# Router pieces behind V's copy, first exponentials ahead of the third K, and the second norm's normalisation on VectorE

**Profile.** How to read it: one execution, slowest core, us unless ns; L and a number is a source line. 1 busy time by engine, 2 the same in 40 slices (tenths; PEclk the granted TensorE clock), 3 DMA queues, 4 the chain that set the end, 5 groups by cost and what they waited for, 6 DMA issues and landing times. The chain is left out here.

```text
span 1380.4 us, 30747 instructions
## 1 busy us (share of the span) xinstructions
PE 1164.6 (84%) x9252; PEld 971.9 (70%) x9252; DVE 988.0 (72%) x3637; ACT 859.1 (62%) x2301; POOL 719.0 (52%) x739
## 2 busy tenths in 40 slices
PE   2899999999999999999928999179878887379992
PEld 2677777777777777777727999147665666269992
DVE  6677787877778787777655676638886787646674
ACT  3588878787778878778724555167544555145551
POOL 2676668686776868677433666200120312536562
PEclk9999999999999999999958999679989898689996
DMA  7999995000000000000032222300000000122225
GB/s 236 216 215 217 211 210 99 2 17 2 13 6 5 13 1 17 1 12 8 10 141 68 75 69 63 128 0 1 7 21 7 24 11 17 37 67 73 73 67 187
DMA packets 116462, 91.33 MB, mean 66 GB/s; under 512 B 8859, under 2 KB 105134, under 8 KB 116064
## 3 DMA queue, kind: packets, MB, share of 16 engines
q1 hardware_dynamic: 103360, 67.38, 21.8%
q0 software_dynamic: 9120, 16.94, 3.7%
q10 hardware_dynamic: 3840, 5.27, 1.1%
HBM read 30.08 MB, written 61.37 MB: 66 GB/s over the span
## 5 line engine op out<-in xcount | busy, mean ns | idle before, releaser
L935 ACT ACTIVATE sc<-sc,mx 128x256 f32<-128x256 f32 x512 | 253.8, 500 | 0.4 <-DVE mx L1016 0.4
L1322 POOL DMA_INDIRECT yt<-yo,xt x156 | 163.3, 1047 | 131.8 <-DVE yo L1428 102.3
L1016 DVE CUSTOM_DVE_ANT_0 sc<-ps,masks 128x256 f32<-128x256 f32 x512 | 186.4, 421 | 50.7 <-PE ps L801 50.4
L1143 POOL TENSOR_TENSOR rot<-rot,sin 128x512 f32<-128x512 f32 x128 | 163.4, 1277 | 108.9 <-DVE rot L1024 108.0
L606 POOL DMA_INDIRECT xg<-r_xw,r_slot x128 | 128.2, 1002 | 165.4 <-DVE r_slot L583 133.0
L944 ACT COPY pT<-pt 128x512 f32<-128x512 f32 x256 | 139.5, 589 | 113.3 <-PE pt L810 113.3
L1382 ACT ACTIVATE hT<-ph,b 128x256 f32<-128x256 f32 x312 | 122.5, 476 | 93.9 <-PE ph L1345 93.8
L810 PE MATMUL pt<-ident,sc 128*128 128x128 f32 x1024 | 144.1, 281 | 14.4 <-DVE V L1036 13.0
L810 PEld LDWEIGHTS pt<-ident,sc 128*128 128x128 f32 x1024 | 109.8, 141 | 60.7 <-issue 43.0
L1363 PE MATMUL py<-w2s,hT 128*128 128x128 f32 x1248 | 152.3, 275 | 0.2
L1363 PEld LDWEIGHTS py<-w2s,hT 128*128 128x128 f32 x1248 | 146.2, 192 | 0.8 <-ACT hT L1382 0.8
(11 more groups left out here) (246 smaller groups left out, 2526.6 us busy)
## 6 DMA issues: line engine op xcount, KB each, us to landing
xg<-zeros SPq DMA_DIRECT2D x76, 520.0 KB, 9.7
xt<-xg SPq DMA_DIRECT2D x78, 130.0 KB, 2.1
got<-yt SPq DMA_DIRECT2D x8, 512.0 KB, 9.1
got<-yt ACTq DMA_DIRECT2D x6, 512.0 KB, 8.8
yt<-yo,xt POOLq DMA_INDIRECT x156, 2.3
xg<-r_xw,r_slot POOLq DMA_INDIRECT x128, 2.3
w<-in_w SPq DMA_DIRECT2D x1, 2048.0 KB, 8.5
out_x<-x SPq DMA_DIRECT2D x8, 256.0 KB, 4.8
```

The source lines that it names most:

```text
L935: nc.scalar.activation(sc[:, b, h, :], sc[:, b, h, :], ACT.Exp, scale=-1.0, bias=mx[:, b, h:h + 1], accum_out=ls[:, c % 2, b, h:h + 1]).th ...
L1016: nc.vector.tensor_tensor_reduce(sc[:, b, h, :], ps[:, h, (b % 2) * 2 * P:(b % 2 + 1) * 2 * P], masks[:, 0 if first else 1, :], -float(HD) ...
L1143: ch.mark(nc.gpsimd.tensor_tensor(rot[:, which, :], rot[:, which, :], s.sin[:, pos(v // CHUNKS)], ALU.mult))
L1322: nc.gpsimd.indirect_dma_start(out=s.yt, out_offset=bass.IndirectOffsetOnAxis(ap=xt[:, k, r, HID:HID + 1].bitcast(U32), axis=0), in_=yo[:, ...
```

**Timings so far.**

| what | value |
|---|---|
| time, median of 3 | 1380.97 us (1380.95 to 1381.19) |
| the profiled execution | 1382.15 us, span 1380.4 us |
| busy share: TensorE, VectorE, ScalarE, GpSimd | 84%, 72%, 62%, 52% |
| window stage, 50 to 655 us: busy TensorE, VectorE, ScalarE, GpSimd | 592.6, 473.3, 485.7, 434.1 us; clock 1.00 |
| second norm, 873 to 913.2 us: busy TensorE, VectorE, ScalarE | 8.9, 22.0, 19.1 us; clock 0.50 |
| last sums, 1355 to 1381 us: busy VectorE | 11.6 us |

**Task.**

```python
x = x + window_attention(layernorm(x))   # 16 heads of 64, rotary, band of 128 keys back, softmax
x = x + mixture(layernorm(x))            # 8 experts, top 2, hidden 512, gelu
x = x + full_attention(layernorm(x))     # one head of 128, per sequence of 2048
x = x + mixture(layernorm(x))            # the same experts
```

**Modification.** Five edits. In the window stage the router's `normalise`, `accumulate` and `slots` stand behind the rotation of Q and the copy of V in VectorE's order, no longer ahead of them. At that stage's start ScalarE computes the first exponentials before it reads the third K, and VectorE copies V twice before it rotates that K. In the second norm the spans are blocks 0, 1 to 3 and 4 to 7 instead of 0 to 2, 3 to 5 and 6 to 7, and VectorE normalises instead of ScalarE. Block 0 of the fetched outputs is no longer split between the two queues: SyncE's queue takes the even blocks, ScalarE's the odd ones, in the second norm and in the last stage.

```diff
 def fetch_outputs(eng, s, got, blocks):
-    for i, k in blocks:
+    for i in blocks:
         r = slice(i * SB_TILES, (i + 1) * SB_TILES)
-        eng.dma_start(got[:, k, r, :], parts[:, k, r, :]).then_inc(s.fetched[i], 16)
-BOTH = slice(0, TOPK)
-ON_SP = [(0, 0)] + [(i, BOTH) for i in range(1, NSB, 2)]
-ON_ACT = [(0, 1)] + [(i, BOTH) for i in range(2, NSB, 2)]
+        eng.dma_start(got[:, :, r, :], parts[:, :, r, :]).then_inc(s.fetched[i], 16)
 def combine(nc, ch, s, got, i, nth):
-    ch.eng.wait_ge(s.fetched[i], (32 if i == 0 else 16) * nth)
+    ch.eng.wait_ge(s.fetched[i], 16 * nth)
...
-        SPANS, XBUF = [(0, 3), (3, 6), (6, NSB)] if collect else [(0, 1), (1, 4), (4, NSB)], 4
+        SPANS, XBUF = [(0, 1), (1, 4), (4, NSB)], 4
...
-                fetch_outputs(sp, s, got, ON_SP)
+                fetch_outputs(sp, s, got, range(0, NSB, 2))
...
-                if collect:
-                    nc.vector.scalar_tensor_tensor(shift[:, r], mean[:, r], -1.0, rstd[:, r],
-                                                   ALU.mult, ALU.mult).then_inc(S["var"], 1)
-                    return
...
-                fetch_outputs(act, s, got, ON_ACT)
+                fetch_outputs(act, s, got, range(1, NSB, 2))
...
-                    act.wait_ge(S["var"], START + var_ready(n))
+                    act.wait_ge(S["var"], START + n + 1)
...
-                if n > 0 and collect:
-                    act.wait_ge(S["var"], START + shift_ready(n - 1))
+                if n > 0:
                     for i in range(*SPANS[n - 1]):
-                        if i >= XBUF:
-                            act.wait_ge(S["tp"], START + i - XBUF + 1)
-                        for k in range(SB_TILES):
-                            t = i * SB_TILES + k
-                            ins = nc.scalar.activation(normalised(i)[:, k, :], s.x[:, t, :], ACT.Identity,
-                                                       bias=shift[:, t:t + 1], scale=rstd[:, t:t + 1])
-                        ins.then_inc(S["xn"], 1)
-                        if i > 0:
-                            keep(i - 1)
...
+                        act.wait_ge(S["tp"], START + i + 1)
+                        nc.scalar.copy(s.xT[:, i * SB:(i + 1) * SB], tp[:, i % 2, :]).then_inc(S["xT"], 1)
...
@@ window_stage, ScalarE
-            read_k(2, pj[:, :])
             probabilities(0, 0)
             probabilities(0, 1)
+            read_k(2, pj[:, :])
@@ window_stage, VectorE
             maxima(0, 0)
             maxima(0, 1)
-            turn_halves(2, 1, pj[:, :])
             keep_v(2, odd)
             keep_v(3, even)
+            turn_halves(2, 1, pj[:, :])
...
-                if routed(sb, c, p, NORM):
-                    rt.normalise(dve, sb - 1)
                 if routed(sb, c, p, CHOOSE):
                     rt.choose(dve, sb - 1)
-                if routed(sb, c, p, SUM):
-                    rt.accumulate(dve, sb - 1)
-                if routed(sb, c, p, SLOTS):
-                    rt.slots(dve, sb - 1)
                 if p == 0:
                     if u + 2 < UNITS:
                         turn_halves(u + 2, 0, pj[:, :])
                     if u + 4 < UNITS:
                         keep_v(u + 4, odd)
+                    if routed(sb, c, p, NORM):
+                        rt.normalise(dve, sb - 1)
+                    if routed(sb, c, p, SUM):
+                        rt.accumulate(dve, sb - 1)
+                    if routed(sb, c, p, SLOTS):
+                        rt.slots(dve, sb - 1)
                     if u > 0:
                         normalise(u - 1)
```

More of the change, by code:

```diff
@@ L258, in norm_stage @@
         m = Memory(nc, ctx)
-        SPANS, XBUF = [(0, 3), (3, 6), (6, NSB)] if collect else [(0, 1), (1, 4), (4, NSB)], 4
-        shift = m.sb(f"shift{tag}", [P, TILES])
+        SPANS, XBUF = [(0, 1), (1, 4), (4, NSB)], 4
         stats = m.sb(f"stats{tag}", [P, TILES, 6])
@@ L276, in span @@
             return slice(SPANS[n][0] * SB_TILES, SPANS[n][1] * SB_TILES)
[L278 to L284, removed]
         def normalised(i):
@@ L351, in _ @@
             if collect:
-                fetch_outputs(act, s, got, ON_ACT)
+                fetch_outputs(act, s, got, range(1, NSB, 2))
             functions(nc, EXP_LN)
-            def keep(i):
-                act.wait_ge(S["tp"], START + i + 1)
-                nc.scalar.copy(s.xT[:, i * SB:(i + 1) * SB], tp[:, i % 2, :]).then_inc(S["xT"], 1)
             for n in range(len(SPANS) + 1):
                 if n < len(SPANS):
-                    act.wait_ge(S["var"], START + var_ready(n))
+                    act.wait_ge(S["var"], START + n + 1)
                     inverse_root(nc, act, tmp[:, 5, span(n)], tmp[:, 0, span(n)], S["std"], START + 2 * n + 2)
```

**Outcome.** Change in run time: +1.4%.

The changed kernel takes 1399.18 us (median of 4; 1398.7 to 1401.56) against 1380.96 us for the kernel before beside it: the ratio is 1.0136, 95% interval 1.0118 to 1.0153. It is 18.2 us slower; 1372.5 us was forecast, with a range up to 1378.

What follows compares the result with a forecast made beforehand. TensorE was taken to bound the window stage, busy 592.6 of 605 us. The terms summed as 1381.0 - 7 - 2.2 + 0.4 = 1372.2 us; 1372.5 us was predicted, range 1369 to 1378.

Steps and rivals of the forecast that it cites:

- The wait for V: Window stage, before the probabilities' transposes: behind V's copy the router's pieces no longer delay it; thirteen waits share 9.7 us.
- "VectorE's next steps come at the same time as before or earlier": Window stage, behind V's copy: little of the gain can be handed back except through the output projection's product, still last.
- The gain of 7 us for the move: Window stage, router's pieces moved behind V's copy: 7 of the 9.7 us of TensorE's waits for V counted as gained.
- The start: Window stage's start: transposes up to 3.26 us sooner, but the next Q projection waits for the third K; 2.2 us gained.
- The second norm: Second norm: VectorE alone ends 1.0 us earlier, block 0 on one queue lands 1.2 us later; net +0.2 us.
- The last sums: Last sum: the 1.00 us gap behind block 0 absorbs its later landing on one queue; +0.2 us.
- The way to slower: Gapless VectorE turns waits for V into waits for normalised output; two collecting stages each lose 2.5 us: about 1385; slower 0.04.

**Why the prediction was wrong.**

The forecast was 1372.5 us; the kernel took 1399.2. The main cause is that the router's short VectorE instructions, moved behind the shuffle that starts GpSimd on turning Q, now run while GpSimd runs, and most of them wait until GpSimd's instruction of 1.28 us has ended. TensorE then waits for the product that stands behind them, and its clock falls behind some of these waits; of the 23.3 us that the move cost, about 10 are time at the lower clock, an estimate from 20.5 us at half speed. With GpSimd made to wait for the pieces, and VectorE's order that of the changed kernel, the kernel took 1364.5 us, 17 us under the kernel before (1381.8 beside it); with the pieces put back alone it took 1376.6 us.

- **The wait for V: right.** The forecast said that the pieces would no longer delay V's copy. TensorE's 13.0 us of waiting for V before the transposes fell out of the trace.
- **"VectorE's next steps come at the same time as before or earlier": the step that failed.** It took the pieces' lengths from their old place, where GpSimd mostly sat idle. In the new place the last step of the refinement took 1.12 us in place of 0.17, the four scalings 2.03 in place of 1.12, and the cast of the slots 0.94 in place of 0.17; summed over the trace these and the router's running sums took 19.6 us longer (6.7 + 6.2 + 4.6 + 2.1). TensorE met that as 19.9 us of waiting at the output projection, in place of 9.7 us for V. The move cost 23.3 us in all: from the second unit's first scores to the end of the last the window stage took 652.7 us with it and 629.4 us with the pieces put back.
- **The gain of 7 us for the move: too small, if the collision is kept out.** With GpSimd held back, that part of the stage took 619.2 us, 10.2 less than with the pieces in their old place (629.4): all 9.7 us of the waits for V, and a little more. That this kernel then fell below the forecast's range of 1369 us is in part luck: 2.8 us of its gain lie in the full attention stage, which no edit touches.
- **The start: the waits right, the clock left out.** 2.2 us were forecast for taking the third K behind the first exponentials; 3.5 were measured (5.98 us from the second scores to the third, 9.45 before). The waits gave what was forecast: the 3.26 us ahead of the first transposes went, and 1.09 us ahead of the next Q projection came. The rest is TensorE's clock, which was granted at 0.50 from 50.7 to 54.0 us behind the old wait and at 1.00 in the kernel after.
- **The second norm: +0.2 forecast, -0.4 measured.** VectorE alone was 1.1 us shorter (1.0 forecast); block 0, now whole on one queue, landed 0.7 us later (1.2 forecast). The last sums, +0.2 forecast, ended 0.1 us later.
- **The way to slower: right symptom, wrong cause and size.** The forecast named, for 1385 us, that waits for V could return as waits for the normalised output because VectorE runs without gaps. They did return there. But a full VectorE was not why: with its order kept and GpSimd held back, that wait went.
- **TensorE's clock was not in the sum.** The moved normalisation cost 1.14 us in three blocks, where the granted clock stayed at 1.00 after a wait of 2.0 us, and 2.7 us in four, where it fell (0.61 over the next 4 us in the first of them). Those four cost about 6.3 us more (4 x 1.57). Behind the last block's sums the clock was 0.50, the 1.2 GHz level, from 692 to 696 us, and the unit lost 4.0 us where the other six lost 0.2 to 0.3. Over the window stage the same matmuls kept TensorE busy 628.6 us, 615.9 with the pieces put back: 12.7 of the 23.3 us.

The rule behind the pieces' waiting can be read in the Trainium skill, SBUF — State Buffer, section "Who interferes with whom": a VectorE instruction with two inputs in SBUF, and some copies, casts and scalar operations, use a pair of ports that GpSimd also needs, and "Issue order, not op shape, decides who blocks." This case's trace agrees: the small piece that came 0.16 us after the start of GpSimd's sum waited to its end (both at 233.34 us), while the copy of V out of PSUM, at 231.16 us beside GpSimd's product, kept its 0.68 us.

**What to carry to other kernels.**

Before moving a VectorE instruction that works in SBUF only, look up what GpSimd does at the new place, and which signal starts it: a piece that stood ahead of that signal had GpSimd's idle time to itself. A move behind it can turn 0.17 us into the rest of a GpSimd instruction, whatever the piece's size, if the piece is of a kind that waits. Where GpSimd has slack, one wait that keeps it back (here 3.36 us of its idle time) can keep the gain: 1364.5 us in place of 1399.2.

**What was not expected of the hardware.**

- The waiting shows as busy time of VectorE, not as idle time: its page rose from 988.0 to 1016.1 us busy, 8.4 us of it the normalisation taken over from ScalarE and 19.6 us the lengthened pieces. No chain of waits names GpSimd there; the lengths of single instructions do. From the trace by source line (least, median and longest ns), the same line in the kernel after:

```profile
L105 DVE SCALAR_TENSOR_TENSOR r_rstd<-r_tmp x16: 161/164/1128, 148.9 to 1208.1; 128x4 f32<-128x4 f32 x16
```

and with GpSimd waiting:

```profile
L105 DVE SCALAR_TENSOR_TENSOR r_rstd<-r_tmp x16: 161/163/228, 148.7 to 1170.5; 128x4 f32<-128x4 f32 x16
```

- The kernel before already had the collision, in the router's running sums. From its trace by source line:

```profile
L558 DVE TENSOR_TENSOR r_acc<-r_acc,r_both x64: 155/167/851, 181.5 to 1198.6; 128x8 f32<-128x8 f32 x64
```

and with GpSimd waiting:

```profile
L522 DVE TENSOR_TENSOR r_acc<-r_acc,r_both x64: 150/166/168, 179.4 to 1179.9; 128x8 f32<-128x8 f32 x64
```

Two of the four sums of each of the seven blocks took 0.82 to 0.85 and 0.51 to 0.52 us before; none did where GpSimd waited. No run shows by itself what this brought.

- Not every instruction that works in SBUF only waits. Beside one and the same GpSimd sum the router's reduction over the picked slots (128x64 to 128x8) kept 0.22 us in all six blocks where the two met, and the cast right behind it took 0.94 us in place of 0.17.

- After the same wait of 2.0 us TensorE's granted clock fell in some blocks and not in others; the runs don't tell what decides it.
